# A two-layer transformer block with routed experts: a ring of eight row blocks instead of four, and TensorE's reads of the expert number moved ahead of the step before

## What was changed

The ring of row blocks has eight places instead of four, so the loops of all engines are unrolled over eight blocks, and the count that the stores have to reach is written for any ring. TensorE's two reads of the expert number move: that of `hidden` from behind the transpose of the next block to ahead of it, that of `output` from behind `turn_hidden` to ahead of it. No arithmetic and no size of an instruction changes.

```diff
-RING = 4
+RING = 8
@@ TensorE
+            chosen = {}
+
+            def choose_hidden(_, r, k, phase):
+                chosen["hidden"] = expert(r * RING + k)
+
+            def choose_output(_, r, k, phase):
+                chosen["output"] = expert(r * RING + k)
+
...
             def hidden(_, r, k, phase):
                 n, j = r * RING + k, k % 2
-                x = expert(n)
+                x = chosen["hidden"]
...
             def output(_, r, k, phase):
                 n, j = r * RING + k, k % 2
-                x = expert(n)
+                x = chosen["output"]
...
-            ticks(e, 1, NR, RING, [(0, turn), (1, hidden), (2, turn_hidden), (3, output)])
+            ticks(e, 1, NR, RING, [(1, choose_hidden), (0, turn), (1, hidden), (3, choose_output), (2, turn_hidden),
+                                   (3, output)])
@@ ScalarE (layer 0) and VectorE (layer 1), out
-                e.wait_ge(stored[j], 32 * r + 16 * (k // 2) + 16)
+                e.wait_ge(stored[j], 8 * RING * r + 16 * (k // 2) + 16)
```

## The program it belongs to

```python
# layer 0 (hidden width 256, gated)
shared = silu(xf @ sW1.T) * (xf @ sW3.T) @ sW2.T
h = silu(einsum('td,efd->etf', xf, eW1)) * einsum('td,efd->etf', xf, eW3)
specialist = einsum('te,etd->td', combine, einsum('etf,edf->etd', h, eW2))
moe_out = shared + specialist

# layer 1 (hidden width 512)
for j in range(8):
    h = relu(einsum('bsh,hf->bsf', x, w1[j]) + b1[j])
    y = einsum('bsf,fh->bsh', h, w2[j]) + b2[j]
    out = out + comb[..., j:j + 1] * y
```

## Where the time went without the edit

| | before |
|---|---|
| median of 3 runs (lowest to highest) | 4166.76 us (4157.64 to 4169.07) |
| the profiled execution: its time, its span | 4166.44 us, 4164.6 us |
| mean granted clock of TensorE | 0.848 |
| busy share of the span: PE, DVE, ACT, POOL | 76%, 71%, 58%, 59% |
| experts of layer 0, 2863 to 3285 us: PE busy | 326.1 of 422 us |
| experts of layer 1, blocks, 3608 to 3913 us: PE busy | 266.3 of 305 us |

### Profiler output for the unedited kernel

The page is one execution under the profiler, slowest core; times in us unless marked ns, Lnnn a source line. Parts: engine busy times, 40 slices in busy tenths (PEclk is TensorE's granted clock), DMA queues, the critical chain, the costliest instruction groups (busy, mean ns, idle before and its releaser), DMA issues. The chain is left out here.

```text
span 4164.6 us, 81759 instructions
## 1 busy us (share of the span) xinstructions
PE 3166.2 (76%) x22888; PEld 2166.6 (52%) x22889; DVE 2951.9 (71%) x5120; ACT 2422.5 (58%) x4263; POOL 2474.0 (59%) x1402
## 2 busy tenths in 40 slices
PE   6847887888777877888788878565777673288899
PEld 3525555555545555555555545454566452277666
DVE  3549999999999999999999999334222354255444
ACT  2238888888888888788888888332333211122211
POOL 3249988988988988888898888602300232400121
PEclk9968888887888888788888888777999786699999
DMA  6460000310000400001300000432322255411342
GB/s 213 166 119 6 6 9 6 53 39 9 7 5 9 71 21 7 6 9 21 71 6 9 6 6 8 141 119 87 110 65 66 91 198 190 139 60 61 102 141 81
DMA packets 214601, 264.36 MB, mean 63 GB/s; under 512 B 29972, under 2 KB 176660, under 8 KB 213972
## 3 DMA queue, kind: packets, MB, share of 16 engines
q1 hardware_dynamic: 172116, 180.45, 15.7%
q0 software_dynamic: 18048, 54.28, 3.8%
q10 hardware_dynamic: 24064, 25.17, 1.9%
HBM read 144.48 MB, written 115.34 MB: 62 GB/s over the span
## 5 line engine op out<-in xcount | busy, mean ns | idle before, releaser
L799 POOL TENSOR_SCALAR at_w<-at_sb,at_m 128x784 f32<-128x784 f32 x512 | 1148.3, 2243 | 248.4 <-DVE at_m L760 239.1
L618 PE MATMUL at_pT<-ident,at_w 128*128 128x128 f32 x5120 | 850.1, 319 | 318.6 <-ACT at_wT L701 288.8
L618 PEld LDWEIGHTS at_pT<-ident,at_w 128*128 128x128 f32 x5120 | 675.9, 162 | 727.3 <-ACT at_wT L701 502.7
L802 POOL TENSOR_TENSOR at_w<-at_w,at_sb 128x784 f32<-128x784 f32 x512 | 949.7, 1855 | 42.7
L681 ACT ACTIVATE at_sb<-at_pS 128x1024 f32<-128x1024 f32 x640 | 670.9, 1049 | 352.1 <-PE at_pS L606 221.2
L701 ACT ACTIVATE at_wT<-at_pT 128x512 f32<-128x512 f32 x1280 | 706.5, 619 | 5.5 <-PE at_pT L618 5.0
L760 DVE MAX8 at_m<-at_cut 128x8 f32<-128x1024 f32 x512 | 628.7, 1228 | 43.6
L737 DVE MAX8 at_m<-at_sb 128x8 f32<-128x1024 f32 x512 | 620.0, 1211 | 48.1 <-ACT at_sb L681 36.8
L691 ACT ACTIVATE at_w<-at_w,at_negm 128x1024 f32<-128x1024 f32 x512 | 597.3, 1167 | 56.4 <-POOL at_w L802 34.3
L755 DVE MATCH_REPLACE8 at_cut<-at_m,at_sb 128x1024 f32<-128x1024 f32 x512 | 618.2, 1207 | 1.9 <-issue 1.8
L608 PE MATMUL at_pS<-at_k,at_q 96*128 96x512 bf16 x1024 | 347.8, 425 | 65.4 <-issue 36.4
(11 more groups left out here) (212 smaller groups left out, 4036.7 us busy)
## 6 DMA issues: line engine op xcount, KB each, us to landing
e_xb<-scr_xs SPq DMA_DIRECT2D x208, 128.0 KB, 2.0
scr_ys<-e_yb SPq DMA_DIRECT2D x176, 128.0 KB, 1.7
at_q<-scr_qP SPq DMA_DIRECT2D x96, 128.0 KB, 5.1
at_k<-scr_kP SPq DMA_DIRECT2D x96, 128.0 KB, 7.4
scr_xs<-pj_zero POOLq DMA_DIRECT2D x18, 512.0 KB, 13.3
scr_o<-at_o ACTq DMA_DIRECT2D x64, 128.0 KB, 1.8
rt_o<-scr_o SPq DMA_DIRECT2D x16, 512.0 KB, 6.9
e_raw<-in_e_w ACTq DMA_DIRECT2D x16, 512.0 KB, 6.3
```

The source lines that it names most:

```text
L618: m = e.transpose(pT[:, j, (c % 4) * P:(c % 4 + 1) * P], w[:, u % R, c * P:(c + 1) * P], ident[:])
L799: e.tensor_scalar(w[:, z, CUT:], sb[:, z, CUT:], m8[:, z, TOPK - 1:TOPK], None, ALU.is_ge).then_inc(pmask, 1)
L802: e.tensor_tensor(w[:, z, CUT:], w[:, z, CUT:], sb[:, z, CUT:], ALU.mult).then_inc(pmask, 1)
```

## Forecast, written ahead of the run

TensorE was taken to set the pace in the two routed-expert stages, at 104 and 72 blocks. Terms 51 + 22 + 10 + 12 = 95 us took 4167 to about 4072 us, range 4040 to 4120 us.

## Timing with the edit

Faster: a run takes 3.3% less time than it did.

| | before | after |
|---|---|---|
| median of 4 runs (lowest to highest) | 4164.74 us (4157.64 to 4169.07) | 4027.99 us (4025.69 to 4028.41) |
| ratio, 95% interval | | 0.9672 (0.9655 to 0.9689) |
| span of the profiled execution | 4164.6 us | 4023.9 us |
| layer 0, first transpose to last product | 420.5 us | 331.4 us |
| between the stages | 231.3 us | 229.6 us |

The four stretches are read from the timelines: the first is 89.1 us shorter, the second 1.7, the third 5.3, the fourth 45.6; the sum is 141.7 us, against 140.7 us in the spans. The gain, 137 us by the medians, is four tenths larger than the 95 us forecast, and most of what was missed lies in layer 1: 33.6 us in its blocks and 5.3 us in its scatter.

The account below looks back on a forecast made before the run.

Parts of the forecast that it names:

- 51 us of waits for rows would go: Layer 0, TensorE's waits for row blocks: eight places give loads about five ticks of lead, so nearly all 51 us goes.
- 22 of 36 us, charged to ScalarE, would come back since the read moved: Layer 0, before the hidden product: wait read as the expert-number register read; 20 to 25 us back, 22 in the sum.
- 10 us, since first products behind a wait ran longer: Layer 0, hidden product: 2.04 instead of 1.65 us behind the wait; one block in three spared 0.3 us, 10 us.
- Layer 1 waits for no rows in its loop: Layer 1 loop: no row waits; its 22.9 and 11.0 us are reads and issue, of which about 12 us goes.
- Nothing for the scatter of layer 1: Scatter ahead of layer 1's loop: the forecast sum held no term for it.
- reads that stop the stream in every block, ending near 4340 us: Both stages, before both transposes: 282 us of stops less 36 + 23 + 51 us saved; slower given 0.06.

## Afterwards

### Why the direction was right and the size was not

**The main cause.** The time came from loads that were issued earlier. Before, the one DMA queue issued the load of a block behind the store of an earlier one, and the rows came when TensorE needed them or later; TensorE's instruction stream stood at the rows, and the register read of the expert number behind it, with the products behind that, began only then. With the ring of eight alone, both reads in their old place, the kernel took 4030.1 us (ratio 0.9689, 0.9669 to 0.9710), the whole change 4028.0 us (0.9672, 0.9655 to 0.9689): the intervals overlap, and the moved reads add nothing that can be measured. And with four places, where only every store went one place later in the queue, it took 4068.8 us: 94 us of about 133 come from the order of load and store.

The starts show the same. From a load's start to the transposes of its rows the median in layer 0 was 2.4 us before, 5.2 us with the stores one place later and 14.5 us with the ring of eight; the landing alone took 2.0 us. And of the 50 blocks of layer 1 before whose landing is recorded, the instruction stream had stood still in 34 (for 0.7 us on average, over 0.2 us in each) and went on within 0.07 us of the landing; with the later stores it did so in none. Added up over its gaps of more than 0.25 us, TensorE's stream stood still for these times:

| us in gaps of the stream | layer 0 | layer 1 |
|---|---|---|
| before | 77.5 | 37.9 |
| reads moved alone | 16.7 | 13.4 |
| four places, later stores | 4.2 | 6.2 |
| ring of eight alone | 2.9 | 3.1 |
| the whole change | 2.2 | 2.0 |

That fits the moved reads adding nothing to the ring: in layer 0, with rows in time, the stream hardly stands still at all, though TensorE has gaps (busy 306.7 of 331.4 us after), and a read takes its time in it wherever it stands.

**A second cause was not in the forecast: the ends of TensorE's loop.** With rows in time, the steps from transposes to first product in four successive blocks of layer 1 were 0.88, 0.70, 0.26 and 0.17 us, the long ones at the turn of the loop. A ring of eight unrolls the loop over eight blocks and halves those turns. TensorE's loop over eight with four places and late stores took 4039.1 us, about 30 us less than late stores alone; with rows as late as before the longer loop gave only 20 us (4140.9 us). The two together make all but 9 us of the ring's effect.

**Point by point.**

- *Layer 0: 51 us of waits for rows would go.* Nearly. Of 53.9 us over the stage 43.3 went; the 10.6 us that are left are the wait for the first rows, which the forecast had counted in.
- *Layer 0: 22 of 36 us, charged to ScalarE, would come back since the read moved.* The cure was named wrongly, and the late row was not what made this idle time: with four places and later stores, rows in time, 48.2 us of it stood in front of the first products (25.0 charged to ScalarE, 23.2 to issue), where it was 49.3 us before (38.2 and 11.1). With the ring and the old place of the reads layer 0 took 332.1 us, with the reads moved 331.4 us. Moving carried the gap from behind the transposes (0.71 to 0.33 us) to in front of them (0.81 to 1.19 us).
- *Layer 0: 10 us, since first products behind a wait ran longer.* The size was right: the step from first product to hidden transposes went from 1.61 to 1.49 us, 12 us over 103 blocks, with the granted clock at 0.99 instead of 0.93. The sum for layer 0 was 83 us forecast, 89 us measured; with one term too large and another cured otherwise than said, that nearness is in part luck.
- *Layer 1 waits for no rows in its loop; of 33.9 us of idle time in front of its first products, read as reads and issue, 12 us would go.* This is the step that failed: layer 1 gave 45.6 us. Its rows were late. Stores one place later alone took it from 311.8 to 284.9 us (26.9 us), the longer loop on top to 270.0 (14.9 us more), the ring of eight alone to 268.8, the whole change to 266.2. The view of waits listed 0.2 us for rows there, and was taken at its word. In one block the rows landed at 3702.7 us, the read began at 3702.9, and the product started at 3703.84; TensorE was still busy with the product before when the rows came, so the delay was booked as 0.32 us of "issue" in front of the product. With the reads alone moved, 19 waits for rows appeared in this loop. The visible idle also understates the loss: without a gap the product starts 0.14 to 0.18 us after the start of transposes that take 0.38 us, so a gap costs its own length and the overlap. The mean step went from 0.87 to 0.23 us; 0.65 us in each of 71 blocks is 46 us.
- *Nothing for the scatter of layer 1.* Its three later waits for rows, 5.8 us, went too.
- *Against it: reads that stop the stream in every block, ending near 4340 us.* Not seen: with the reads alone moved the kernel took 4086.7 us, 76 us faster than before.

The two parts of the change were added up as if each cured a cost of its own. In large part they cure the same one, a stream that stands at late rows: a read moved ahead of the wait uses that time, and a row in time ends it. Alone they gave 133 us and 76 us, together 137 us.

The Trainium skill, in "Perfetto Trace Analysis", section "Sequencer Loop", says that an engine's sequencer pushes engine instructions into a queue and starts executing control instructions itself. The trace agrees: the read (0.30 us) stands in the record of TensorE's sequencer, at 3702.9 us, while TensorE was still busy with the product before. It did not run ahead of the rows, though: it began 0.2 us behind the landing of those that the transposes ahead of it needed.

The Trainium skill, in "Perfetto Trace Analysis", section "DMA Optimizations", says that it may make sense, above all with loops, to give inputs and outputs an issuing engine each. No run here put them on two queues; the run with later stores shows on one queue what a store ahead of a load cost (94 us).

### What to carry to other kernels

Look at when loads are issued and what stands ahead of them in their queue, before adding buffers: a load behind the store of a recent result has the lead of that result. Here four places were enough for 94 of the 133 us once the stores stood one place further back. In a stage where TensorE reads registers or turns loops, compare the starts of successive steps over many blocks, not only the listed waits: a late row can hide as "issue" on the step behind it. Two remedies for one exposed cost are not added; price each alone, and the pair as the larger of them.

### What the runs showed of the hardware

- A register read by TensorE took 0.30 us, and the product that needed it started about 1 us after the read began (3702.9 to 3703.84 us), behind a row that came late.
- In layer 0 after the change TensorE's instruction stream stood still for 2.2 of 331.4 us (gaps over 0.25 us), while TensorE was busy for 306.7 us; moving a register read in it moved the idle time from one step to the next, 1.52 us for both steps either way.
- At the turn of TensorE's loop of four blocks the steps from transposes to first product took 0.88 and 0.70 us, where blocks inside the loop took 0.26 and 0.17 us (four places, later stores).
- In layer 0 the granted clock was 0.93 with 43.2 us of waits for rows in 49 of 104 blocks (the first left out) and 0.99 without them; the step from first product to hidden transposes was 12 us shorter in sum.
